# Seven instead of six matmul groups of an LSTM step ahead of the wait for the second half of the state

### Which function is being tuned?

```python
def mixer(x, ...):                        # per token; a1, b1, a2, b2 come from cond
    mid = gelu(x @ base_down + (x @ a2) @ b2.T)
    return x + mid @ base_up.T + (mid @ b1) @ a1.T

x = x + mixer(x, cond, ...)
xz = x @ Wx + b                           # 512 -> 2048 columns (i, f, o, g)
def step(h, c, xz_t):
    z = xz_t + h @ Wh                     # (8 x 512) @ (512 x 2048)
    i, f, o, g = sigmoid, sigmoid, sigmoid, tanh of the four parts of z
    c = f * c + i * g
    h = o * tanh(c)
    return h, c
return x + hs                             # the h of 1024 steps in a row
```

### What does the change do?

`recur` gets a parameter that picks which of the two parts of Wh it does. The second bank's chunk 1, of which both parts followed behind the first bank's end, is split: its `wh_hi` group now stands ahead of the wait for `h_ok[1]`, and its `wh_lo` group where both stood. Ahead of the wait there are seven groups and not six, and the first bank's signal comes behind the eleventh group of the step and not behind the tenth. The groups and their number are the same.

```diff
-                def recur(parity, n_half, chunks, stop=False):
+                def recur(parity, n_half, chunks, stop=False, terms=range(2)):
                     for kb in chunks:
-                        for part in range(2):
+                        for part in terms:
                             for q in range(KC):
                                 mm = nc.tensor.matmul(
...
                             recur(s % 4, 0, (0, 1))
                             pe.wait_ge(seed_ok[1], t + 1)
                             recur(s % 4, 1, (0,))
+                            recur(s % 4, 1, (1,), terms=(0,))
                             pe.wait_ge(h_ok[1], t + 1)
                             recur(s % 4, 0, (2, 3), stop=True).then_inc(z_ps[0], 1)
-                            recur(s % 4, 1, (1,))
+                            recur(s % 4, 1, (1,), terms=(1,))
                             recur(s % 4, 1, (2, 3), stop=True).then_inc(z_ps[1], 1)
```

### What did one profiled run look like?

One profiled execution on the slowest core, in us unless ns is written; L12 is line 12 of the kernel. 1 busy time (PEld: TensorE's weight loads), 2 busy tenths in 40 slices (PEclk: granted clock), 3 DMA queues, 4 the chain that ended last, 5 costly groups with the idle time before them and its releaser, 6 DMA issues.

```text
span 3995.4 us, 183445 instructions
## 1 busy us (share of the span) xinstructions
PE 3879.4 (97%) x74808; PEld 2750.1 (69%) x74808; DVE 3037.7 (76%) x15234; ACT 1746.4 (44%) x8337; POOL 275.7 (7%) x287
## 2 busy tenths in 40 slices
PE   6799999999999999999999999999999999999998
PEld 2577776777777777677777777677777777767775
DVE  6377777777777777777777777777777777777776
ACT  0044444444444444444444444444444444444443
POOL 1000000000000000000000000000000000000001
PEclk9999999999999999999999999999999999999999
DMA  9311111111111111111111111111111111111111
GB/s 384 112 29 30 31 29 30 28 28 32 32 30 29 27 31 30 31 31 29 32 26 27 32 32 29 30 27 32 29 31 30 29 32 27 27 31 32 30 30 27
DMA packets 141990, 162.50 MB, mean 41 GB/s; under 512 B 26296, under 2 KB 96952, under 8 KB 140000
## 3 DMA queue, kind: packets, MB, share of 16 engines
q1 hardware_dynamic: 137808, 145.37, 13.5%
q0 software_dynamic: 608, 4.26, 0.3%
q10 hardware_dynamic: 2736, 1.12, 0.1%
HBM read 65.13 MB, written 17.30 MB: 21 GB/s over the span
## 4 chain that ended last, share of the span: by engine, by line
PE 81%; DVE 7%; ACT 6%; issue 2%; POOL 0%; DVEq 0%; ACTq 0%; DMA 0%; SPq 0%; POOLq 0%
PE bank L773 44%; PE bank L762 22%; PE bank L734 6%; PE bank L703 5%; ACT bank L831 3%; DVE zt L930 2%; ACT gt L845 2%; PE bank L739 2%; PE bank L708 1%; DVE z L936 1%; DVE arena L924 1%; ACT os L850 1%; DVE arena L964 1%; DVE parts L942 1%; DVE h_st L972 1%
## 5 line engine op out<-in xcount | busy, mean ns | idle before, releaser
L773 PE MATMUL bank<-wh_hi,h_st 128*32 128x256 f16 x32768 | 1866.4, 274 | 32.7 <-DVE h_st L972 15.9
L773 PE MATMUL bank<-wh_lo,h_st 128*32 128x256 f16 x32768 | 1856.4, 273 | 6.0 <-issue 6.0
L845 ACT ACTIVATE gt<-z 128x64 f32<-128x64 f32 x2048 | 512.0, 250 | 2043.5 <-DVE z L936 2043.5
L762 PE MATMUL bank<-wx_m,arena 128*128 128x512 f32 x2088 | 1169.7, 644 | 0.7 <-DVE arena L913 0.7
L930 DVE STREAM_TRANSPOSE zt<-bank 128x256 f32<-128x256 f32 x2048 | 920.9, 450 | 328.1 <-PE bank L773 316.4
L773 PEld LDWEIGHTS bank<-wh_hi,h_st 128*32 128x32 f16 x32768 | 870.8, 96 | 319.3 <-DVE h_st L972 221.8
L831 ACT ACTIVATE bank<-arena,turn_mask 128x256 f32<-128x256 f32 x2050 | 943.0, 460 | 30.4 <-DVE arena L998 30.4
L773 PEld LDWEIGHTS bank<-wh_lo,h_st 128*32 128x32 f16 x32768 | 879.1, 97 | 13.2
L942 DVE SCALAR_TENSOR_TENSOR parts<-gt 128x32 f32<-128x32 f32 x2048 | 392.8, 192 | 243.8 <-ACT gt L845 243.8
L936 DVE TENSOR_TENSOR z<-zt 128x64 f32<-128x64 f32 x2048 | 463.0, 226 | 35.2
L957 DVE TENSOR_TENSOR h_st<-os,tc 128x16 f16<-128x16 f32 x2048 | 356.1, 174 | 159.8 <-ACT tc L856 159.8
(11 more groups left out here) (102 smaller groups left out, 1440.8 us busy)
## 6 DMA issues: line engine op xcount, KB each, us to landing
arena<-arena SPq DMA_DIRECT2D x1040, 64.0 KB, 2.0
arena<-in_L_cond_W_dram SPq DMA_DIRECT2D x16, 2048.0 KB, 13.5
arena<-in_x_dram SPq DMA_DIRECT2D x144, 128.0 KB, 3.2
out_dram<-arena SPq DMA_DIRECT2D x264, 64.0 KB, 1.7
arena<-in_L_cond_Wh_dram SPq DMA_DIRECT2D x4, 1024.0 KB, 16.5
arena<-in_L_cond_Wx_dram POOLq DMA_DIRECT2D x4, 1024.0 KB, 13.5
arena<-in_L_cond_b_dram ACTq DMA_DIRECT2D x1, 1024.0 KB, 5.4
arena<-in_L_cond_W_dram SPq DMA_DIRECT2D x1, 1024.0 KB, 9.2
```

The costliest lines, as they stand in the source:

```text
L762: mm = nc.tensor.matmul(proj_bank[buf][:], tokens, wx_m[:, kb, D * q:D * (q + 1)], start=(kb == 0), stop=(kb == KC - 1))
L773: mm = nc.tensor.matmul(z_bank[n_half][32 * q:32 * q + 4 * NB, 0:256], h_st[:, parity, kb, :], wh_v[part][:, kb, :, q, 64 * n_half:64 * n_ ...
L845: nc.scalar.activation(gt[half][:, 0:8, :], z[half][:], ACT.Tanh, scale=gate_s).then_inc(gt_ok[half], 1)
```

### How fast was the old version?

| what | before |
|---|---|
| median time, us | 3997.61 (3994.57 to 4000.65) |
| profiled execution: its time, its span, us | 3997.18, 3995.4 |
| granted TensorE clock, share of full | 0.994 |
| TensorE matmul busy | 3879.4 us, 97% |
| VectorE, ScalarE busy | 3037.7 us (76%), 1746.4 us (44%) |
| recurrent matmuls (L773), of each Wh part | 32768, mean 274 and 273 ns |
| idle of L773's matmuls until the state's last operation (L972) | 15.9 us in all, 51 times |
| idle of L773's weight loads until L972 | 221.8 us in all, 959 times |

### Faster or slower?

Change in run time: +2.6%.

The changed kernel took 4098.83 us (4098.69 to 4098.97), the kernel before 3997.61 us: a ratio of 1.0255, 95% interval 1.0231 to 1.028, 101 us slower. The profiled execution took 4098.69 us, with a span of 4096.9 us at a granted clock of 0.995. TensorE did the same 74808 matmuls.

The account below looks back on a forecast made before the run. The prediction took the kernel to be bound by a 3.65 us loop through TensorE and VectorE, 1024 steps long. One beat more per step, 1024 x 0.109 = 112 us, less a few us of waits, gave 4107 us, range 4078 to 4120.

Parts of the forecast that it names:

- a loop of dependences: Recurrent step: every link from TensorE's groups through VectorE to the next weight load waits for the one before; 3.65 us.
- that beat of 0.11 us: Recurrent step: one group's time added on the way to the first half's signal, 0.109 us in each of 1024 steps.
- the wait for the second half: Ahead of the seventh group: what the change could save, but already covered, the group starting on its beat at 2000.84.
- its later work: VectorE's work after the first half: moves with the first half, since VectorE serves the halves in order; no separate size.
- The sum: Whole recurrent loop: 1024 x 0.109 = 112 us slower, less a few us of waits, giving 4107 us.
- a few us of the waits: Whole run: saving taken off the 112 us, a few us out of 15.9 us of waits for the state.
- the 15.9 us: Whole run: all waits of recurrent matmuls for the state that show in the trace.
- steps that something else had held: Recurrent loop: some steps hide part of the beat behind VectorE's other work, widening the range downwards; no separate size.
- The prediction's rival: Recurrent step: TensorE's work fills the period, slack absorbs the delayed signal, about 3990 us; within 2% had chance 0.14.

### Why was the prediction right, and what it mis-sized?

**What bounds the step.** The prediction said that the recurrent step is a loop of dependences (TensorE's groups up to the first bank's end, VectorE's transpose, gates and state, the next step's first weight load), although TensorE was busy for 97% of the span. That held. With one of the four chunks of the input projection left out of the loop, TensorE had 224 us less of busy time, and a lightened step still took 3.65 us; the idle time before the next step's first weight load grew from 0.20 to 1.05 us instead. (That kernel's total rose all the same, by a wait that lies outside these steps and is told in the last section.) The Trainium skill says in "Trainium Kernel Development and Optimization", Performance Expectations, that matmul busy time is a bad metric for how close a kernel is to roofline, since matmuls are pipelined. This case's traces agree: matmuls were busy for 97% and weight loads for 69%, and less work for TensorE shortened no ordinary step.

**The main cause.** The first bank's signal comes one group later in every step, the eleventh and not the tenth, and that beat of 0.11 us, from one group's start to the next one's, stands in the loop: the step grew from 3.65 to 3.77 us, all of it between the step's first group and the first bank's last (1.10 and not 0.99 us). From the first recurrent matmul to the last, the kernel grew by 105 us. With the wait put back behind six groups and the signal left behind eleven, the kernel took 4094.2 us, 2.5% over the kernel before, about as the change did. With the wh_hi and wh_lo groups of the second bank's first two chunks taken apart, but wait and signal left in their places, it took 3994.4 us, beside 3994.0 us for the kernel before. So neither the wait nor the new order costs the time, but the place of the signal.

**Nothing to save at the wait.** The prediction said that the wait for the second half was already covered: the weight load behind it went out at 2000.80 and the seventh group began at 2000.84, on its beat. That held. Without the wait ahead of it the seventh group begins at the same place in the step (0.67 us and not 0.66). Its load idled 0.07 us before the change (the sixth's ended at 2000.73) and no longer does, and no matmul is earlier for it. The room in which the wait was hidden is less than one group wide: with five groups ahead, the sixth group's load idled 0.18 us and the kernel took 4070.9 us, 1.9% more. The Trainium skill, "TensorE: Matmul & The Clock Gate", Step-by-step: what each phase is for, says that the next tile's weights load while this tile's matmul runs. The trace agrees for these groups: before the change the seventh group's load at 2000.80 went out while the sixth, begun at 2000.73, still ran.

**The second bank.** The prediction said that its later work would move with the first, though its signal stays. It did: its last group began 1.65 us into the step in both kernels, and its transpose moved from 1.98 to 2.07 us, because VectorE serves the halves in order. The second half of the state is written 0.40 us into the next step in both kernels (2000.58 less 2000.18 before, 2001.22 less 2000.82 after), so it moved by the whole beat.

**What was mis-sized.** The sum took 0.109 us for each of 1024 steps, 112 us, less a few us of the waits; 101 us were measured. The trace has the first recurrent matmul at 205.1 us before and 201.3 us after, the last at 3977.6 and 4079.0 us. So the loop grew by 105.2 us, 0.103 us a step, and the part ahead of it was 3.8 us shorter, which the change does not touch; in the traces of the other four kernels the loop begins at 200.5 to 201.6 us, so these 3.8 us belong to the one execution that was profiled before, not to the change. The few us that the sum took off for waits were a misreading: all 51 waits of the 15.9 us stand before the first group of a step, which waits for the first half of the state, and none before the seventh group. So there was nothing to take off. What the loop lacks to 112 us are steps that something else had held, as the prediction allowed for in its range. One kind is where TensorE's own work does fill the step. Before, the step from 2036.76 ended with the state written at 2040.37 and the next weight load only 0.09 us later, not 0.05, and with no wait for the state marked:

```profile
2036.76 0.29 PE L773 MATMUL bank<-wh_hi,h_st 128*32 128x256 f16 x4
...
2040.19 0.18 DVE L972 TENSOR_TENSOR h_st<-arena,h_st 128x16 f16<-128x16 f32 x1
...
2040.46 0.10 PEld L773 LDWEIGHTS bank<-wh_hi,h_st 128*32 128x32 f16 x4
```

After, the same step waits for the state as the others do:

```profile
2084.02 0.29 PE L773 MATMUL bank<-wh_hi,h_st 128*32 128x256 f16 x4 [0.20 <-DVE h_st L973]
...
2087.79 0.10 PEld L773 LDWEIGHTS bank<-wh_hi,h_st 128*32 128x32 f16 x4 [0.18 <-DVE h_st L973]
```

It took 3.70 us before and 3.77 us after: a slack of 0.05 us hid part of the beat. The starts of the first groups show the same at two steps of every 32. These 64 steps hide 3 us in all. Most of the rest, 4 us, stands in the first and the third step of each block of 32, and was not followed further.

**The other side.** The prediction's rival, that TensorE's own work fills the period, holds for those two steps of every 32, as far as was followed: with five groups ahead of the wait, which makes TensorE's own groups 0.08 us later, they took 3.79 us and not 3.70, more than the ordinary 3.74 us of that kernel. For the ordinary steps the lightened kernel rules it out.

### What carries over to other kernels?

In a recurrent step, count what each engine must finish before it signals the next one, not only what stands ahead of a wait: work pulled ahead of a wait is free only as long as it is not also pulled ahead of a signal on the loop. Look first whether the wait delays a matmul at all; a weight load that starts late but in time for its matmul costs nothing. Look also for which group the waits are that a list adds up, before a saving is taken from them. A loop like this has a balance point, here six groups: one more delays the first half's signal (2.5% slower), one fewer lets the wait show and delays the second half's (1.9% slower).

### What did the runs show that was not expected?

Leaving matmuls out of TensorE's loop made the kernel slower in the one execution taken, 4017.1 beside 3994.0 us, though its ordinary steps were as long as before. Of the extra 23 us, 21 stand at the turns of the loop, every 128 steps: at one turn the weight load waited 3.07 us for nothing that the profile shows, and the step took 7.78 us and not 3.68. The granted clock there was 0.51 of the full 2.4 GHz, which is the level of 1.2 GHz, and the first groups behind the gap began 0.21 us apart and not 0.11; in the lightened steps, with 1.05 us of idle time before the weight load, the granted clock stayed at 1.00. What makes the turn slow in the shorter loop no run here shows.
